# Four graph layers on one core: the tail of an attention group spread by tables, and the last layer's products and sums in another order and on another engine

## The chip, the cores and the metric

The kernel runs on one core of a Trainium2 chip. The metric is device time in microseconds (us) of one execution. Engines: TensorE (PE; its weight loads PEld), VectorE (DVE), ScalarE (ACT), GpSimd (POOL) and the queue of SyncE (SP), which issues most of the DMAs.

## The reference, cut to what matters

Four residual layers over 4096 nodes of 256 features, all with the same 0/1 matrix `adj` (4096 x 4096). The change touches the end of the third and the fourth.

```
h = relu(layernorm(x));  x = x + L0(h, adj)      # A @ (h W + b) / column degree
h = relu(layernorm(x));  x = x + L1(h, adj)      # normalized adjacency, relu
h = relu(layernorm(x));  x = x + L2(h, adj)      # attention
   h2 = h @ W; sim = norm(h2) @ norm(h2).T
   out = softmax(sim + log(adj + 1e-8)) @ h2 + bias
h = relu(layernorm(x));  x = x + L3(h, adj)
   head = adj / sqrt(rowsum(adj)); inc = adj + head
   out = (inc @ h) / rowsum(inc)
```

## The kernel before

**Attention.** The 32 row tiles of 128 rows form 8 groups of 4 (`GB`, `NG`). Only one triangle of the score matrix is computed. Group g takes `NB - g*GB` steps, 32 for group 0, down to 8 for group 6 and 4 for group 7; `order` lists the steps, `opens[g]` is a group's first step, and the first four steps of a group are its diagonal ones, which are narrower. A step has two halves: `weights`/`weights_low` (DVE L950, L957) with `exps` and `weights_high` (ACT L1385, L1391) make the weights for the step's own rows, and `mirror` (PE transposes L1663), `mirror_weights`/`mirror_low` (DVE L976, L985) with `mirror_high` (ACT L1398) make those of the mirrored block. PE multiplies both with the values (L1613, L1614, L1644, L1675), and the next step's transpose waits until `mirror_weights` has emptied its bank. `add_mirror` (L996) and at a group's end four `group_sum` (L1008) add up results.

**The tail of a group.** `group_tail(g, i)`, i = 0 to 16 (`TAIL = 17`), turns a finished group into the operands of the last layer: 0 the denominators (L1018, L1020), 1 to 4 the residuals (L1024), 5 to 8 statistics (L1029, L1032), 9 the variances (L1035), then a root on POOL (L626), 10 the shift (L1039). Then for each of the group's two pairs of tiles, k = 2g and 2g + 1: `next_rows` on ACT (L1407, L1410), `make_sums` (11 and 14; DVE L1055, L1056, L1058), `plain_low` (12 and 15; L1063), `sums_high` on ACT (L1415, L1417) and `sums_low` (13 and 16; L1069, L1071), which counts `lo3_done`. `tail_at(n)` hands out the items of group g - 1 over group g's steps: 1 a step in long groups, 2 in groups of 16 and 12 steps, 3 in groups 6 and 7.

**The last layer.** It is a product of 2 x 2 blocks done with seven products instead of eight (`FACTORS`, `multiply`, PE L1714). There are 16 output pairs n; each has seven products, m = 0 to 6, of 16 matmuls each over the pairs k of tiles, so 1792 matmuls in all. The factors are bitwise differences of adjacency blocks (`dif1`, `dif2`, `dif5`, `dif6`, `dif7`, `edge_mask`, `sign`), full-width DVE instructions of 2048 words here called bulk ones. For the first three pairs, products 0 to 2 run k by k as `lo3_done` lets them; then `last_four(n)` does products 3 to 6. ACT copies products 0 to 3 from PSUM (L1456, L1459; `copied`), POOL makes two differences (L630, L632; `side_done`), DVE reads product 4 in `first_differences` (L1152 to L1157; `tiles_step`) and the rest in `two_tiles` (L1164 to L1178; `epi_done3`), ACT and SP store the tiles (L397).

Product 6 is written to the bank from which `first_differences` still reads product 4, which is why it waits:

```
                pe.wait_ge(sem["tiles_step"], 8 * n + 2)
                pe.wait_ge(sem["dif7_done"], made(p))
```

Of the kernel before, what the change touches and what calls it, by code (L numbers as in the profile page):

```python
# [4 lines left out]
P = 128  # L5
# [44 lines left out]
def gnn_kernel(nc, x, adj, w0, b0, w1, w2, bias2, out):  # L50
# [3 lines left out]
    GB = 4  # L54
# [12 lines left out]
    with ExitStack() as ctx:  # L67
# [335 lines left out]
        def _(sp):  # L403
# [109 lines left out]
        def _(pool):  # L513
# [113 lines left out]
            for n in range(NB // 2):  # L627
                pool.wait_ge(sem["copied"], 4 * n + 2)
                since(pool, sem["tiles_step"], 8 * n)
                nc.gpsimd.tensor_tensor(rows_a[:, :, P:D], copies[1], copies[0], ALU.subtract).then_inc(sem["side_done"], 1)  # L630
                pool.wait_ge(sem["copied"], 4 * n + 4)
                nc.gpsimd.tensor_tensor(rows_b[:, :, 0:P], copies[3], copies[2], ALU.subtract).then_inc(sem["side_done"], 1)  # L632
# [3 lines left out]
        def _(dve):  # L636
# [457 lines left out]
            def dif5(p, r=None):  # L1094

                if p > 1:
                    dve.wait_ge(sem["products_done"], 4 * GB * (p - 1))
# [5 lines left out]
            def dif1(p):  # L1103

                if p > 1:
                    dve.wait_ge(sem["products_done"], 4 * GB * (p - 1))
# [39 lines left out]
            def first_differences(n):  # L1146


                dve.wait_ge(sem["products_done"], 4 * n + 2)
                dve.wait_ge(sem["copied"], 4 * n + 4)  # L1150
                since(dve, sem["tiles_step"], 8 * n)
                nc.vector.tensor_tensor(rows_b[:, :, P:D], halves_of(n, 4), copies[3], ALU.subtract).then_inc(sem["tiles_step"], 1)  # L1152
                nc.vector.tensor_tensor(rows_a[:, :, 0:P], halves_of(n, 4), copies[2], ALU.subtract).then_inc(sem["tiles_step"], 1)  # L1153
                dve.wait_ge(sem["tiles_step"], 8 * n + 1)
                nc.vector.tensor_tensor(rows_b[:, :, P:D], rows_b[:, :, P:D], copies[0], ALU.subtract).then_inc(sem["tiles_step"], 1)
                dve.wait_ge(sem["tiles_step"], 8 * n + 2)
                nc.vector.tensor_tensor(rows_a[:, :, 0:P], rows_a[:, :, 0:P], copies[1], ALU.subtract).then_inc(sem["tiles_step"], 1)  # L1157

            def two_tiles(n):

                k_a, k_b = rows_of(n)
                dve.wait_ge(sem["products_done"], 4 * n + 3)
                dve.wait_ge(sem["tiles_step"], 8 * n + 3)
                nc.vector.tensor_tensor(rows_b[:, :, P:D], rows_b[:, :, P:D], halves_of(n, 5), ALU.subtract).then_inc(sem["tiles_step"], 1)  # L1164
                dve.wait_ge(sem["side_done"], 2 * n + 2)
                dve.wait_ge(sem["tiles_step"], 8 * n + 5)
                since(dve, sem["epi_done3"], 2 * n)
                nc.vector.tensor_tensor(xn[1], rows_b[:, 0, :], rows_b[:, 1, :], ALU.add).then_inc(sem["tiles_step"], 1)  # L1168
                dve.wait_ge(sem["tiles_step"], 8 * n + 6)
                nc.vector.scalar_tensor_tensor(xs[:, k_b, :], xn[1], f3[:, k_b:k_b + 1], xs[:, k_b, :],  # L1170
                                               ALU.mult, ALU.add).then_inc(sem["epi_done3"], 1)
                dve.wait_ge(sem["products_done"], 4 * n + 4)
                dve.wait_ge(sem["tiles_step"], 8 * n + 4)
                nc.vector.tensor_tensor(rows_a[:, :, 0:P], rows_a[:, :, 0:P], halves_of(n, 6), ALU.subtract).then_inc(sem["tiles_step"], 1)  # L1174
                dve.wait_ge(sem["tiles_step"], 8 * n + 7)
                nc.vector.tensor_tensor(xn[0], rows_a[:, 0, :], rows_a[:, 1, :], ALU.add).then_inc(sem["tiles_step"], 1)  # L1176
                dve.wait_ge(sem["tiles_step"], 8 * n + 8)
                nc.vector.scalar_tensor_tensor(xs[:, k_a, :], xn[0], f3[:, k_a:k_a + 1], xs[:, k_a, :],  # L1178
# [4 lines left out]
            for n in range(NS):  # L1183
# [25 lines left out]
                for i in tail_at(n):  # L1209
                    group_tail(order[n][0] - 1, i)  # L1210
                if n + 1 < NS and mirrored[n + 1]:
                    mirror_weights(n + 1)
            for i in range(5):
                group_tail(NG - 1, i)
            group_tail(NG - 2, 12)
            for i in range(5, 7):
                group_tail(NG - 1, i)
            group_tail(NG - 2, 13)
            for i in range(7, 10):
                group_tail(NG - 1, i)  # L1220
            group_tail(NG - 2, 14)
            group_tail(NG - 1, 10)
            group_tail(NG - 2, 15)
            group_tail(NG - 2, 16)
            for i in range(11, TAIL):
                group_tail(NG - 1, i)
            dve.wait_ge(sem["t_done"], n_mirrored[NS])
            dif2(0)
# [5 lines left out]
            for n in range(NB // 2):  # L1234
# [20 lines left out]
                first_differences(n)  # L1255
# [13 lines left out]
        def _(act):  # L1269
# [159 lines left out]
            for n in range(NS):  # L1429
# [12 lines left out]
                for i in tail_at(n):  # L1442
                    group_tail(order[n][0] - 1, i)
                if n + 1 < NS and mirrored[n + 1]:
                    mirror_high(n + 1)
            for i in range(tail_at(NS - 1)[-1] + 1, TAIL):
# [4 lines left out]
            for n in range(NB // 2):  # L1451
                act.wait_ge(sem["three_done"], n + 1)
                since(act, sem["tiles_step"], 8 * (n - 1) + 4)
                since(act, sem["side_done"], 2 * n)
                for j in range(2):
                    nc.scalar.activation(copies[j], halves_of(n, j), ACT.Copy).then_inc(sem["copied"], 1)  # L1456
                act.wait_ge(sem["products_done"], 4 * n + 1)
# [9 lines left out]
        def _(pe):  # L1467
# [241 lines left out]
            def multiply(n, m, k):  # L1709
# [14 lines left out]
            def last_four(n):  # L1724
# [71 lines left out]
```

## Time and profile before

| what | value |
|---|---|
| median of 3 runs | 1375.94 us (1373.32 to 1377.07) |
| the profiled execution's own time | 1374.71 us |
| its span | 1372.9 us, mean granted TensorE clock 0.99 |
| PE busy | 1317.1 us (96%) |
| DVE busy | 1004.9 us (73%) |
| ACT busy, POOL busy | 554.6 us, 156.3 us |
| last layer on PE | from 1160.75 to 1368.9 us of the span |

Durations come from the profiled execution. DVE is not the engine with the most work, but where PE waits it is DVE for which it waits, so the reader should look at stretches, not at the shares.

### The profile page before, as it was taken

To read this page: it belongs to the slowest core of one execution; us is meant where nothing else is said; L and a number is where in the kernel's file an instruction comes from. 1 tells how busy PE (TensorE), PEld (TensorE's weight loads), DVE (VectorE), ACT (ScalarE), POOL (GpSimd) and SP (SyncE) were. 2 spreads that over 40 slices of the span, in tenths; PEclk is the share of its full clock that TensorE was granted. 3 is DMA by queue.
4 is the path that set the end of the run, shared out by engine and by line. 5 is a ranking of instruction groups with operands and counts; after the bars stand their busy time and mean duration, and the time that the engine had idled before them with its cause. 6 is when DMAs were issued, how large, how long until landed. Compare 5 with 4: busy or idle time off the path is not lost. (4 is left out here: it accounts for less than half of the span.)

```text
span 1372.9 us, 26517 instructions
## 1 busy us (share of the span) xinstructions
PE 1317.1 (96%) x9996; PEld 996.8 (73%) x9996; DVE 1004.9 (73%) x2022; ACT 554.6 (40%) x1320; POOL 156.3 (11%) x225
## 2 busy tenths in 40 slices
PE   4899999989999999999999999999999998899998
PEld 3688888864555555567777777777777776688887
DVE  6899898958355555567787887768787878886753
ACT  3587545626222322344434544544545544211100
POOL 1000000012322222210000000000000000122111
PEclk8999999999999999999999999999999999999999
DMA  9999999720211120300120110111101101451500
GB/s 240 270 325 335 387 398 372 277 66 16 62 63 53 56 62 1 108 24 32 32 63 24 32 32 24 32 39 32 32 24 32 32 9 48 115 132 39 147 24 24
DMA packets 82573, 141.18 MB, mean 103 GB/s; under 512 B 8720, under 2 KB 50704, under 8 KB 82448
## 3 DMA queue, kind: packets, MB, share of 16 engines
q1 hardware_dynamic: 79376, 137.39, 31.7%
q10 hardware_dynamic: 3072, 2.10, 0.5%
q8 instruction: 81, 1.33, 0.4%
q14 instruction: 44, 0.36, 0.1%
HBM read 118.49 MB, written 20.97 MB: 102 GB/s over the span
## 5 line engine op out<-in xcount | busy, mean ns | idle before, releaser
L1476 PE MATMUL ps<-val_hi,ring 128*128 128x257 f16 x1024 | 226.5, 274 | 0.0
L1477 PE MATMUL ps<-val_lo,ring 128*128 128x256 f16 x1024 | 226.4, 273 | 0.0
L1514 PE MATMUL ps<-ring,acc 128*128 128x512 fp8e4 x512 | 194.1, 379 | 5.3 <-DVE acc L841 5.3
L1627 PE MATMUL ps<-hnt 128*128 128x512 f16 (+3 forms) x864 | 197.6, 365 | 0.0
L1515 PE MATMUL ps<-ring,acc 128*128 128x512 fp8e4 x512 | 194.0, 379 | 0.0
L1398 ACT ACTIVATE ring<-ring 128x512 f16<-128x512 f32 (+2 forms) x133 | 79.3, 596 | 229.1 <-DVE ring L976 228.8
L704 DVE STREAM_TRANSPOSE ring<-acc 128x1024 uint8<-128x1024 uint8 x128 | 151.3, 1218 | 24.4 <-DMA acc<-in_adj 24.3
L976 DVE SCALAR_TENSOR_TENSOR ring<-ring,ps 128x512 f32<-128x512 fp8e4 (+2 forms) x133 | 85.7, 644 | 95.0 <-PE ps L1663 94.7
L1613 PE MATMUL ps<-val_hi,hs 128*128 128x257 f16 x534 | 146.0, 273 | 0.3 <-DVE hs L957 0.3
L1644 PE MATMUL ps<-val_hi,hs 128*128 128x257 f16 x534 | 145.8, 273 | 0.0
L1614 PE MATMUL ps<-val_lo,hs 128*128 128x256 f16 x534 | 145.7, 273 | 0.0
L1613 PE MATMUL ps<-val_hi,ring 128*128 128x257 f16 x490 | 134.5, 275 | 5.5 <-DVE ring L985 3.1
L1278 ACT ACTIVATE hnt<-ring 128x512 bf16<-128x512 uint8 (+1 forms) x192 | 115.2, 601 | 60.1 <-DVE ring L704 60.1
L1675 PE MATMUL ps<-val_hi,ring 128*128 128x257 f16 x490 | 133.5, 272 | 0.0
L1614 PE MATMUL ps<-val_lo,ring 128*128 128x256 f16 x490 | 132.8, 271 | 0.0
L1627 PEld LDWEIGHTS ps<-hnt 128*128 128x128 f16 x864 | 83.6, 98 | 64.5 <-issue 1.1
L1477 PEld LDWEIGHTS ps<-val_lo,ring 128*128 128x128 fp8e4 x1024 | 100.5, 98 | 14.6 <-issue 0.6
L1476 PEld LDWEIGHTS ps<-val_hi,ring 128*128 128x128 fp8e4 x1024 | 100.5, 98 | 13.1
L1385 ACT ACTIVATE ring<-ps 128x512 f32<-128x512 f32 (+2 forms) x144 | 81.0, 563 | 56.9 <-PE ps L1627 56.1
L957 DVE SCALAR_TENSOR_TENSOR hs<-ring,hs 128x512 f16<-128x512 f32 (+2 forms) x144 | 93.1, 647 | 10.6 <-ACT hs L1391 10.6
L985 DVE SCALAR_TENSOR_TENSOR ring<-ring 128x512 f16<-128x512 f32 (+2 forms) x133 | 86.4, 650 | 14.9 <-ACT ring L1398 3.5
L1391 ACT ACTIVATE hs<-ring 128x512 f16<-128x512 f32 (+2 forms) x144 | 86.1, 598 | 22.1 <-DVE ring L950 22.1
(215 smaller groups left out, 2294.5 us busy)
## 6 DMA issues: line engine op xcount, KB each, us to landing
acc<-in_adj SPq DMA_DIRECT2D x256, 256.0 KB, 7.7
at_dram<-ring SPq DMA_DIRECT2D x32, 512.0 KB, 8.7
ring<-at_dram SPq DMA_DIRECT2D x64, 256.0 KB, 2.9
ring<-at_dram SPq DMA_DIRECT2D x24, 512.0 KB, 3.9
ring<-at_dram SPq DMA_DIRECT2D x9, 1024.0 KB, 9.3
val_lo<-at_dram SPq DMA_DIRECT2D x4, 1024.0 KB, 10.7
xs<-in_x SPq DMA_DIRECT2D x12, 256.0 KB, 11.1
val_hi<-at_dram SPq DMA_DIRECT2D x3, 1024.0 KB, 8.9
```

Of the source, the lines that this page charges most:

```text
L704: nc.vector.transpose(dst, src).then_inc(sem["tr_done"], 1)
L957: nc.vector.scalar_tensor_tensor(lo1[n % 2][:, k:GW], p1[n % 2][:, k:GW], PSC, hi1[n % 2][:, k:GW], ALU.mult, ALU.subtract).then_inc(sem[" ...
L1278: nc.scalar.activation(junk[n % 4][:, 0:width], at_bits[g % 4][:, t, 0:width], ACT.Copy, accum_out=part[g % 2][:, t:t + 1]).then_inc(sem[" ...
L1476: nc.tensor.matmul(ps[:, k % 8, 0:D + 1], lhs, val_hi0[:, t, 0:D + 1], start=(t == 0), stop=False)
L1477: last = nc.tensor.matmul(ps[:, k % 8, 0:D], lhs, val_lo0[:, t, :], start=False, stop=(t == NB - 1))
L1514: nc.tensor.matmul(ps[:, bank + c, :], g_hi[:, t, c * P:(c + 1) * P], src, start=(t == 0), stop=False)
L1515: last = nc.tensor.matmul(ps[:, bank + c, :], g_lo[:, t, c * P:(c + 1) * P], src, start=False, stop=(t == NB - 1))
L1613: nc.tensor.matmul(ps[:, bank, 0:n], lhs, hi[:, t, 0:n], start=start, stop=False)
L1614: return nc.tensor.matmul(ps[:, bank, 0:D], lhs, lo[:, t, :], start=False, stop=stop)
L1627: last = nc.tensor.matmul(ps[:, 4 + n % 2, k:GW], hnt[:, a, c, j * P:(j + 1) * P], hnt[:, b, c, g * GW + k:(g + 1) * GW], start=(c == 0 an ...
L1644: last = nc.tensor.matmul(ps[:, b, 0:D + 1], lo1[n % 2][:, b * P:(b + 1) * P], val_hi0[:, j, 0:D + 1], start=False, stop=(j == NB - 1 if g ...
L1675: last = nc.tensor.matmul(ps[:, bank, 0:D + 1], lo2[m % 2][:, b * P:(b + 1) * P], val_hi0[:, g * GB + b, 0:D + 1], start=False, stop=(b == ...
```

## The change

`tail_at` reads tables of (item: step of the next group) and may hand out the tail of more than one group in a step; ACT has its own tables, in which items stand a step or more from DVE's. After the last step, items of groups 6 and 7 and `dif2(0)` are interleaved anew. In the last layer product 3 of the first three pairs is multiplied over k = 0 to 11 right behind products 0 to 2, and with them for k = 12 to 15; ACT also copies product 4; POOL makes six instructions a pair instead of two, and `first_differences` is gone from DVE; products 5 and 6 share a bank. Rows and copies have a second buffer each by the parity of n.

```diff
-        def tail_at(n):
-
-            g = order[n][0]
-            length, a = NB - g * GB, n - opens[g]
-            per = 1 if length >= TAIL else 2 if 2 * length >= TAIL else 3
-            return range(a * per, min(TAIL, (a + 1) * per)) if g > 0 else range(0)
+        WIDE = {0: 0, 1: 0, 2: 1, 3: 1, 4: 2, 5: 2, 6: 3, 7: 4, 8: 5, 9: 5, 10: 6, 11: 8, 12: 8, 13: 10, 14: 11, 15: 11, 16: 13}
+        CLOSE = {0: 0, 1: 0, 2: 0, 3: 1, 4: 1, 5: 1, 6: 2, 7: 2, 8: 2, 9: 2, 10: 3, 11: 5, 12: 5, 13: 6, 14: 7, 15: 7, 16: 8}
+        CLOSE_ACT = {10: 4, 12: 6, 13: 6, 15: 8}
+        FINAL = {0: 0, 1: 0, 2: 0, 3: 1, 4: 1, 5: 2, 6: 2, 7: 3, 8: 3}
...
+            for g in range(NG - 1):
+                length = NB - (g + 1) * GB
+                if length > GB:
+                    steps = (WIDE_ACT if act else WIDE) if length > 2 * GB else (CLOSE_ACT if act else CLOSE)
+                else:
+                    steps = {} if act else FINAL
+                found += [(g, i) for i, s in steps.items() if opens[g + 1] + s == n]
...
+            pe.wait_ge(sem["difs_done"], 1)
+            for n in range(3):
+                for k in range(12):
+                    multiply(n, 3, k)
             for k in range(12, NB // 2):
                 pe.wait_ge(sem["lo3_done"], k + 1)
...
             def last_three(n):
 
                 p = n // GB
-                pe.wait_ge(sem["difs_done"], 3 * p + (2 if p > 0 else 1))
-                for k in range(NB // 2):
-                    last = multiply(n, 3, k)
-                last.then_inc(sem["products_done"], 1)
-                since(pe, sem["tiles_step"], 8 * (n - 1) + 7)
+                since(pe, sem["copied"], 5 * n)
                 pe.wait_ge(sem["difs_done"], 3 * p + 2)
...
-                since(pe, sem["tiles_step"], 8 * (n - 1) + 5)
+                since(pe, sem["tiles_step"], 4 * (n - 1) + 2)
...
-                pe.wait_ge(sem["tiles_step"], 8 * n + 2)
                 pe.wait_ge(sem["dif7_done"], made(p))
...
+                act.wait_ge(sem["products_done"], products(n, 1))
+                since(act, sem["side_done"], 6 * n)
+                nc.scalar.activation(copies[4], halves_of(n, 4), ACT.Copy).then_inc(sem["copied"], 1)
...
+                nc.gpsimd.tensor_tensor(b[:, :, P:D], copies[3], copies[0], ALU.add).then_inc(sem["side_done"], 1)
+                nc.gpsimd.tensor_tensor(a[:, :, 0:P], copies[2], copies[1], ALU.add).then_inc(sem["side_done"], 1)
+                pool.wait_ge(sem["copied"], 5 * n + 5)
+                pool.wait_ge(sem["side_done"], 6 * n + 3)
+                nc.gpsimd.tensor_tensor(b[:, :, P:D], copies[4], b[:, :, P:D], ALU.subtract).then_inc(sem["side_done"], 1)
+                pool.wait_ge(sem["side_done"], 6 * n + 4)
+                nc.gpsimd.tensor_tensor(a[:, :, 0:P], copies[4], a[:, :, 0:P], ALU.subtract).then_inc(sem["side_done"], 1)
```

On DVE, in steps 3 and 4 of group 6, items 9, 10 and 11 of group 5 stood ahead of `mirror_weights` (L976). Before:

```order
L985 SCALAR_TENSOR_TENSOR ring<-ring 128x128 [waits hi2_done]
L957 SCALAR_TENSOR_TENSOR hs<-ring,hs 128x512 [waits hi1_done]
L1035 TENSOR_SCALAR small<-small 128x4 [waits stats3_done]
L1039 SCALAR_TENSOR_TENSOR small<-small 128x4 [waits rstd3_ready]
L1055 TENSOR_TENSOR w_all<-misc 128x256 [waits lo3_done,h3_done]
L1056 SCALAR_TENSOR_TENSOR w_all<-misc 128x256
L1058 TENSOR_TENSOR w_all<-misc 128x128
L976 SCALAR_TENSOR_TENSOR ring<-ring,ps 128x512 [waits t_done,lo2_done,c2_loaded0]
```

The same place of the changed kernel, where L1002 is `mirror_weights`, L1061 item 9 and L1065 item 10 (its line numbers are 26 higher here):

```order
L1061 TENSOR_SCALAR small<-small 128x4 [waits stats3_done]
L1002 SCALAR_TENSOR_TENSOR ring<-ring,ps 128x128 [waits t_done,lo2_done,c1_loaded0]
L976 SCALAR_TENSOR_TENSOR ring<-ring 128x512 [waits exp_done,lo1_done,c1_loaded1]
L1011 SCALAR_TENSOR_TENSOR ring<-ring 128x128 [waits hi2_done]
L983 SCALAR_TENSOR_TENSOR hs<-ring,hs 128x512 [waits hi1_done]
L1065 SCALAR_TENSOR_TENSOR small<-small 128x4 [waits rstd3_ready]
L1002 SCALAR_TENSOR_TENSOR ring<-ring,ps 128x512 [waits t_done,lo2_done,c2_loaded0]
```

Item 9 has moved one step ahead, and item 11 two steps back, out of these rows.

On DVE, where group 6 ends and group 7 opens, nothing of a tail stood between the four `group_sum` and `mirror_weights`. Before:

```order
L1008 TENSOR_TENSOR acc<-acc,ps 128x257 [waits acc_added,pv1_done] x4
L976 SCALAR_TENSOR_TENSOR ring<-ring,ps 128x384 [waits t_done,lo2_done,c1_loaded2]
L950 SCALAR_TENSOR_TENSOR ring<-ring 128x128 [waits exp_done,lo1_done]
L985 SCALAR_TENSOR_TENSOR ring<-ring 128x384 [waits hi2_done]
L957 SCALAR_TENSOR_TENSOR hs<-ring,hs 128x128 [waits hi1_done]
L996 TENSOR_TENSOR acc<-acc,ps 128x257 [waits acc_added,pv2_done]
L1018 RECIPROCAL small<-acc 128x4 [waits x3_done,group_out]
```

The changed kernel there (L1034 is `group_sum`, L1081 to L1084 item 14, L1089 item 15, L1095 and L1097 item 16 of group 5):

```order
L1034 TENSOR_TENSOR acc<-acc,ps 128x257 [waits acc_added,pv1_done] x4
L1081 TENSOR_TENSOR w_all<-misc 128x256 [waits lo3_done,h3_done]
L1082 SCALAR_TENSOR_TENSOR w_all<-misc 128x256
L1084 TENSOR_TENSOR w_all<-misc 128x128
L1089 TENSOR_TENSOR acc<-misc,acc 128x2x128 [waits hi3_done]
L1002 SCALAR_TENSOR_TENSOR ring<-ring,ps 128x384 [waits t_done,lo2_done,c1_loaded2]
L976 SCALAR_TENSOR_TENSOR ring<-ring 128x128 [waits exp_done,lo1_done]
L1011 SCALAR_TENSOR_TENSOR ring<-ring 128x384 [waits hi2_done]
L983 SCALAR_TENSOR_TENSOR hs<-ring,hs 128x128 [waits hi1_done]
L1022 TENSOR_TENSOR acc<-acc,ps 128x257 [waits acc_added,pv2_done]
L1095 TENSOR_TENSOR hnt<-w_all,hnt 128x4x128 [waits sums_high]
L1097 TENSOR_TENSOR acc<-w_all,acc 128x128
```

Items 14, 15 and 16 now stand in this stretch.

On GpSimd, one output pair had two instructions. Before:

```order
L630 TENSOR_TENSOR hs<-w_all 128x2x128 [waits copied]
L632 TENSOR_TENSOR hs<-w_all 128x2x128 [waits copied]
```

In the changed kernel it has six:

```order
L649 TENSOR_TENSOR hs<-w_all 128x2x128 [waits copied]
L651 TENSOR_TENSOR hs<-w_all 128x2x128 [waits copied]
L652 TENSOR_TENSOR hs<-w_all 128x2x128
L653 TENSOR_TENSOR hs<-w_all 128x2x128
L656 TENSOR_TENSOR hs<-misc,hs 128x2x128 [waits side_done,copied]
L658 TENSOR_TENSOR hs<-misc,hs 128x2x128 [waits side_done]
```

The last two take what `first_differences` did on DVE, from ACT's copy of product 4.

## Rows read from the trace of the kernel before

**Rows 1.** The page: engine line (busy us, share, instructions).
```profile
PE 1317.1 (96%) x9996; PEld 996.8 (73%) x9996; DVE 1004.9 (73%) x2022; ACT 554.6 (40%) x1320; POOL 156.3 (11%) x225
```
**Rows 2.** Who PE waited for, whole span: us in total, times, longest.
```profile
PE ps L1714 <- DVE acc L1071: 3.1, 3, 1.9
...
PE ps L1714 <- DVE hs L1153: 2.9, 5, 1.0
```
**Rows 3.** The same for the stretch 600 to 1100 us.
```profile
PE ps L1613 <- DVE acc L996: 0.9, 2, 0.4
```
**Rows 4.** Busy us by stretch; PEclk is the granted clock.
```profile
1116.01:1148.45 32.44, 27.50 (x217) 20.69 (x215) 26.91 (x68) 15.70 (x33) 1.01 (x1) 1.00 0.01 1
1148.45:1161.00 12.55, 9.75 (x81) 7.37 (x80) 10.19 (x32) 3.07 (x8) 0.00 (x0) 1.00 0.01 2
```
**Rows 5.** PE in order of time, groups 6 and 7: start, us.
```profile
1125.12 0.28 PE L1613 MATMUL ps<-val_hi,ring 128*128 128x257 f16 x1 [0.51 <-DVE ring L985]
...
1133.46 0.63 PE L1663 MATMUL ps<-ident_f,ring 128*128 128x128 f32 x4 [2.18 <-DVE ring L976]
1134.76 0.28 PE L1613 MATMUL ps<-val_hi,ring 128*128 128x257 f16 x1 [0.67 <-DVE ring L985]
...
1140.88 0.27 PE L1613 MATMUL ps<-val_hi,ring 128*128 128x257 f16 x1 [1.58 <-DVE acc L996]
...
1160.40 0.28 PE L1613 MATMUL ps<-val_hi,ring 128*128 128x257 f16 x1 [1.35 <-DVE ring L985]
```
**Rows 6.** DVE in order of time, group 6, steps 3 and 4.
```profile
1130.43 0.17 DVE L1039 SCALAR_TENSOR_TENSOR small<-small 128x4 f32<-128x4 f32 x1 [1.12 <-POOL small L626]
1131.76 0.42 DVE L1055 TENSOR_TENSOR w_all<-misc 128x256 f32<-128x256 f32 x1 [1.16 <-ACT misc L1407]
...
1132.63 0.68 DVE L976 SCALAR_TENSOR_TENSOR ring<-ring,ps 128x512 f32<-128x512 fp8e4 x1
```
**Rows 7.** DVE in order of time, from group 6 into group 7.
```profile
1148.45 1.41 DVE L1008 TENSOR_TENSOR acc<-acc,ps 128x257 f32<-128x257 f32 x4
1149.78 0.55 DVE L976 SCALAR_TENSOR_TENSOR ring<-ring,ps 128x384 f32<-128x384 fp8e4 x1
...
1153.19 0.55 DVE L950 SCALAR_TENSOR_TENSOR ring<-ring 128x384 f32<-128x384 fp8e4 x1
```
**Rows 8.** DVE in order of time, after the attention.
```profile
1162.34 0.16 DVE L1035 TENSOR_SCALAR small<-small 128x4 f32<-128x4 f32 x1
...
1176.89 0.28 DVE L1071 TENSOR_TENSOR acc<-w_all,acc 128x128 f16<-128x128 f32 x1
...
1179.73 0.29 DVE L1071 TENSOR_TENSOR acc<-w_all,acc 128x128 f16<-128x128 f32 x1
1179.93 2.29 DVE L1117 TENSOR_TENSOR ring<-ring 128x2048 int32<-128x2048 int32 x1
...
1184.98 2.29 DVE L1124 TENSOR_TENSOR ring<-ring 128x2048 int32<-128x2048 int32 x1
```
**Rows 9.** The chain that ended last: a stretch of 400 matmuls of the last layer.
```profile
1268.39 43.88 PE ps L1714 x400
```
**Rows 10.** POOL in order of time: two instructions of pairs 1 and 3.
```profile
1195.92 0.73 POOL L632 TENSOR_TENSOR hs<-w_all 128x256 f32<-128x256 f32 x1
...
1213.22 2.65 POOL L630 TENSOR_TENSOR hs<-w_all 128x256 f32<-128x256 f32 x1 [7.89 <-ACT w_all L1456]
```
**Rows 11.** DVE in order of time, beside the second of them.
```profile
1213.01 2.28 DVE L1108 SCALAR_TENSOR_TENSOR ring<-val_hi 128x2048 int32<-128x2048 int32 x1
1215.21 2.81 DVE L1117 TENSOR_TENSOR ring<-val_lo,val_hi 128x2048 int32<-128x2048 int32 x1
```
**Rows 12.** ACT in order of time, between pairs 0 and 1.
```profile
1192.22 2.15 ACTq L397 DMA_DIRECT2D out<-xs  x4
1194.50 0.66 ACT L1456 ACTIVATE w_all<-ps 128x256 f32<-128x256 f32 x2 [8.79 <-DVE xs L1178]
```
**Rows 13.** Busy us and granted clock (the 0.50) while the last pairs of tiles arrive.
```profile
1180.00:1182.00 2.00, 1.92 (x9) 1.20 (x9) 2.00 (x2) 0.66 (x2) 0.33 (x1) 0.50 0.00 0
```

More of the change, by code:

```diff
@@ L1144, in prepare @@
                     dif7(0, r)
[L1146 to L1157, printed above, removed]
@@ L1174, in two_tiles @@
[L1174 to L1178, printed above, removed]
+                a, b = rows_a[n % 2], rows_b[n % 2]
@@ new lines, in two_tiles @@
+                dve.wait_ge(sem["products_done"], products(n, 2 if n == LAST else 3))
+                dve.wait_ge(sem["side_done"], 6 * n + 5)
+                nc.vector.tensor_tensor(b[:, :, P:D], b[:, :, P:D], halves_of(n, 5), ALU.subtract).then_inc(sem["tiles_step"], 1)
+                dve.wait_ge(sem["tiles_step"], 4 * n + 1)
+                if n < LAST:
+                    dve.wait_ge(sem["side_done"], 6 * n + 6)
+                    nc.vector.tensor_tensor(a[:, :, 0:P], a[:, :, 0:P], halves_of(n, 6), ALU.subtract).then_inc(sem["tiles_step"], 1)
@@ new lines, in two_tiles @@
+                nc.vector.tensor_tensor(b[:, 0, :], b[:, 0, :], b[:, 1, :], ALU.add).then_inc(sem["tiles_step"], 1)
+                dve.wait_ge(sem["tiles_step"], 4 * n + (3 if n < LAST else 2))
+                nc.vector.scalar_tensor_tensor(xs[:, k_b, :], b[:, 0, :], f3[:, k_b:k_b + 1], xs[:, k_b, :],
+                                               ALU.mult, ALU.add).then_inc(sem["epi_done3"], 1)
+                if n == LAST:
+                    dve.wait_ge(sem["products_done"], products(n, 3))
+                    dve.wait_ge(sem["side_done"], 6 * n + 6)
+                    nc.vector.tensor_tensor(a[:, :, 0:P], a[:, :, 0:P], halves_of(n, 6), ALU.subtract).then_inc(sem["tiles_step"], 1)
+                    dve.wait_ge(sem["tiles_step"], 4 * n + 3)
@@ L1179, in two_tiles @@
+                nc.vector.tensor_tensor(a[:, 0, :], a[:, 0, :], a[:, 1, :], ALU.add).then_inc(sem["tiles_step"], 1)
+                dve.wait_ge(sem["tiles_step"], 4 * n + 4)
+                nc.vector.scalar_tensor_tensor(xs[:, k_a, :], a[:, 0, :], f3[:, k_a:k_a + 1], xs[:, k_a, :],
                                                ALU.mult, ALU.add).then_inc(sem["epi_done3"], 1)
@@ L1208, in _ @@
                         group_sum(order[n][0], b)
-                for i in tail_at(n):
-                    group_tail(order[n][0] - 1, i)
+                for g, i in tail_at(n):
+                    group_tail(g, i)
                 if n + 1 < NS and mirrored[n + 1]:
                     mirror_weights(n + 1)
+            group_tail(NG - 2, 9)
             for i in range(5):
                 group_tail(NG - 1, i)
+            group_tail(NG - 2, 10)
+            for i in range(5, 8):
+                group_tail(NG - 1, i)
+            group_tail(NG - 2, 11)
             group_tail(NG - 2, 12)
[L1216 to L1221, printed above, removed]
+            group_tail(NG - 1, 8)
+            group_tail(NG - 1, 9)
+            dve.wait_ge(sem["t_done"], n_mirrored[NS])
+            dif2(0)
             group_tail(NG - 1, 10)
-            group_tail(NG - 2, 15)
-            group_tail(NG - 2, 16)
+            for i in range(13, TAIL):
+                group_tail(NG - 2, i)
             for i in range(11, TAIL):
                 group_tail(NG - 1, i)
-            dve.wait_ge(sem["t_done"], n_mirrored[NS])
-            dif2(0)
             dif1(0)
@@ L1441, in _ @@
                     exps(n + 2)
-                for i in tail_at(n):
-                    group_tail(order[n][0] - 1, i)
+                for g, i in tail_at(n, act=True):
+                    group_tail(g, i)
                 if n + 1 < NS and mirrored[n + 1]:
                     mirror_high(n + 1)
-            for i in range(tail_at(NS - 1)[-1] + 1, TAIL):
+            for i in range(TAIL):
                 group_tail(NG - 2, i)
@@ L1772, in _ @@
                 last.then_inc(sem["three_done"], 1)
-                last_four(n)
+                pe.wait_ge(sem["difs_done"], 3 * (n // GB) + (2 if n >= GB else 1))
+                for k in range(NB // 2):
+                    last = multiply(n, 3, k)
+                last.then_inc(sem["products_done"], 1)
+                last_three(n)
 _INS = ['x', 'adj', 'L0_gnn_W', 'L0_gnn_b', 'L1_gnn_weight', 'L2_gnn_weight', 'L2_gnn_bias']
```

64 lines of the change are left out of this document (32 added, 32 removed).

## The prediction, as it was made before the changed kernel had run

> **What bounds the kernel now.** The page first: PE is busy for 1317.1 of 1372.9 us [rows 1], so only its gaps and the stretches of low clock can be won; no matmul is removed. Then the list of who waited for whom, for PE: from 600 to 1100 us it lost 0.9 us in two waits [rows 3], though a tail runs beside every group there. The gaps this change can reach lie behind 1116 us. By stretches, group 6 lasts 32.44 us with PE busy 27.50 and DVE 26.91, group 7 12.55 us with 9.75 and 10.19 [rows 4]: DVE has as much to do as PE, and wherever it waits, PE waits soon. In order of time PE stands still for 0.51, 2.18, 0.67 and 1.58 us in group 6 and ends group 7 behind a wait of 1.35 [rows 5]; its last attention matmuls end at 1160.75. Then comes the last layer, to 1368.9: 208.15 us. Its 1792 matmuls cost 0.1095 us each (400 in 43.88 us, less the 0.16 by which the last one's pipeline overhangs, [rows 9]), 196.2 us in all. So 11.95 us are lost, behind `lo3_done` (3.1 us of waits), behind `first_differences` (2.9), some smaller ones [rows 2], and at half clock: the granted clock is 0.50, the 1.2 GHz level, at 1180 to 1182, after PE had stood idle between the last pairs of tiles [rows 13].
>
> **Long groups.** The tables put at most two items into a step, as in the groups of 16 and 12 steps before, whose only waits are those of [rows 3]; none has a wait between DVE and ACT, since ACT's items stand a step ahead. I take the 0.9 us as won; the bounds are 0.9 and nothing.
>
> **Group 6.** Before, item 10 waits 1.12 us for POOL and item 11 1.16 us for ACT, and item 11 itself takes 0.87, from its start to L976's [rows 6]; this makes L976 late and gives the 2.18 us, the later crowd gives the 0.67 and the 1.58. The new order has item 9 a step earlier, item 10 behind other work and item 11 two steps on: 4.43 us would go. But the group before now leaves something. Items 14 and 15 of group 4 stand between the `group_sum` and L976: a 256-wide DVE instruction lets the next start 0.33 us later (four in 1.33 us, [rows 7]), so 0.87 + 0.34 = 1.2 us. Item 16 comes in step 1: a 512-wide and a 128-wide instruction, 0.9. The first part is half hidden (0.4 us of new wait on PE), and both make L985 late where it already costs 0.51 [rows 5]: that wait becomes 2.2. So PE is 2.1 us late in step 3 and then finds L976 ready: 4.43 - 2.1, and 0.5 because DVE's last step no longer lags behind PE there: 2.85 us won. Bounds: 4.9 if that late L985 is hidden, 1.5 if item 13, which stands in the same step as ACT's item 12, waits longer than the 0.6 us I count.
>
> **Group 7.** Here DVE is the bound (10.19 us busy beside PE's 9.75, [rows 4]). Between the `group_sum` and L950 of step 2, 4.7 us later before [rows 7], now stand 0.6 (the wait for item 13), 1.2 (14 and 15) and 0.9 with a 0.5 us wait for ACT (16): 3.2 us. Two statistics items of 0.54 move behind the group, which returns 1.1. So the attention ends 2.1 us later after group 7's start than before: a loss of 2.1; bounds 3.2 and 0.5. The attention as a whole: -0.9 - 2.85 + 2.1 = **-1.65 us**.
>
> **Between attention and the first pairs.** Times from the end of attention's matmuls. Before, item 9 starts at +1.6 [rows 8] and two waits of POOL and ACT follow, of the size of [rows 6]; the last pair of tiles arrives at +19.3, `dif6` (L1124) ends at +26.5 [rows 8]. Now two statistics items (1.1) come first, the 2.3 us of waits are filled, and `dif2` (2.29) stands before item 13. POOL's root for group 7 then runs beside `dif2`; I add 0.65 us for that. From the third item 13 on, the ping-pong of DVE and ACT costs 2.85 us a pair of tiles as before (L1071 at 1176.89 and 1179.73, [rows 8]). So the last pair of tiles arrives at +21.2, 1.9 us later, `dif1` ends at +24.0 and `dif6` at +26.2. PE has 144 matmuls instead of 108 ahead (15.8 us) and 12 a pair after them, so its three waits become one, of 1.55 us, before the last; then 1.45 for `dif1` and 0.65 for `dif6`.
>
> **GpSimd's six instructions.** One takes 0.73 us alone; beside back-to-back bulk work of DVE it took 2.65, while L1108 ran 2.28 and the next L1117 was stretched to 2.81 [rows 10, 11]. I read it so: POOL gets through one instruction per bulk one. Alone six take 4.2 us, so copies 0.7 + POOL 4.2 + DVE 0.9 to `tiles_step` and 0.9 to the first tile + 2.15 of store issues on ACT [rows 12] make about 9.1 us a pair. That is inside the 12.25 us of PE from pair 3 on, but pairs 0 to 2 have only three products left, 5.25 us. Pair 0 has `dif1`, `dif6` and `edge_mask` beside it: POOL is done at +31.6. Following the chain, PE waits 0.35 before product 5 of pair 1, 1.3 before product 4 and 2.1 before product 5 of pair 2: pair 2 ends at +44.2, where 336 matmuls alone would end at +36.8. Pair 3 has four bulk instructions beside POOL; `two_tiles(3)` ends at +66.1, `dif7` of the next group of pairs at +68.4, and product 6 of pair 4 waits 1.5 us. At the later groups of pairs the copies come early, and the 0.5 us waits for `first_differences` there go. In sum 7.4 + 1.5 = 8.9 us lost instead of 11.95: **-3.05 us**, the same three instructions and stores after the last matmul. The bounds of a POOL instruction, 0.73 and 2.65, make this -5.5 and, if all of pairs 0 to 3 take the larger, +2.
>
> The Trainium skill (GPSIMD Engine Reference, 8. Key points) says that GpSimd shares its SBUF interfaces with VectorE and contends with instructions of two SBUF inputs or in a 2-port mode. By it the six additions to POOL are the dangerous part; the trace agrees, 2.65 instead of 0.73 us [rows 10].
>
> **The sum.** 1374.71 - 1.65 - 3.05 = 1370.0 for the profiled execution, which is 1.2 us below the median of the three runs; by that median 1371.2, so I say 1371. What a measurement of this kernel can tell from no change is about 0.3%, 4.1 us: under 1371.8 is faster.
>
> **The rivals.** (1) The forecast, 1368.8 to 1373.3: 50%. (2) More is won: the extra items at the two group borders are hidden, as DVE work is in the long groups (+2.1 and +2.1 gone), 1366.8; for it speaks that PE's queue runs ahead, against it that DVE already has 10.19 us in 12.55 [rows 4]. 20%. (3) Less: the attention gives back all it wins (+1.65), because an item waits for ACT at a border, and the clock falls to half behind the 1.55 + 1.45 us of waits, as it did before [rows 13]; that costs up to 3.4 us, of which the chain of pairs 0 to 2 hides half: 1371.2 + 1.65 + 1.7 = 1374.5, within 0.3%. 23%. (4) Slower: POOL becomes the bound. The chain of 9.1 us passes PE's 12.25 when its instructions take over 0.73 + 3.1/6 = 1.25 us on average; with four bulk ones at 2.1 us more each it is 17.5. It decides if this happens at each of the three borders between groups of four pairs and is not made up there: 3 x 5.25, less the 3.05, gives 1384. Against it: only pair 3 has all four bulk instructions beside its POOL work. 7%.
>
> From the cases: the forecast's interval lies two thirds under 1371.8, so faster 0.31 + 0.20 = 0.51, within 0.3% 0.19 + 0.23 = 0.42, slower 0.07. The range 1366 to 1376.5 leaves out a tenth at each side.
>
> **What would show it.** In the profile after: no wait of PE on L1002 near 1131 us and one of about 2 us on L1011 a few us earlier; the stretch of group 7 longer by about 2 us; DVE without POOL and ACT waits behind the attention; PE's first long wait in the last layer only before the last pair of tiles; POOL instructions of 2 to 2.8 us beside bulk work and 0.7 elsewhere; waits before products 4 and 5 of pairs 1 and 2, none from pair 5 on. Wrong would be: a border that costs 3 us or nothing, a POOL share that makes pair 3 or 7 late by more than 3 us, or a longer low clock.

## The result, and the profile after

The changed kernel takes **1370.27 us** (median of 7 runs, 1365.32 to 1372.03) where the kernel before takes 1374.41 (7 runs on the same chip); the ratio is **0.996, 95% interval 0.9945 to 0.9974**. The profiled execution took 1367.61 us (span 1365.8), 7.1 less than the profiled one of before. The page, as in [rows 1]:

```profile
PE 1312.9 (96%) x9996; PEld 995.4 (73%) x9996; DVE 983.8 (72%) x1958; ACT 558.6 (41%) x1336; POOL 215.2 (16%) x289
```

64 DVE instructions went and 64 POOL ones came. From the starts of the four `group_sum` in the trace the 7.10 us divide so: 0.53 ahead of the attention (code that the change doesn't touch, so chance), groups 0 to 3 alike to 0.06, group 4 62.34 to 61.76, group 5 44.88 to 44.28, group 6 -2.45, group 7 +1.19, and the last layer on PE 208.14 to 203.97, -4.17. So the attention gave 2.4 us and the last layer 4.2, 6.6 us in all; the two medians are 4.1 us apart. Busy us by stretch, groups 6 and 7, as in [rows 4]:

```profile
1114.34:1144.33 29.99, 27.76 (x217) 20.69 (x215) 26.67 (x68) 15.36 (x33) 1.01 (x1) 1.00 0.01 2
1144.33:1158.07 13.74, 9.70 (x78) 7.31 (x79) 11.24 (x34) 3.67 (x10) 0.00 (x0) 1.00 0.01 2
```

PE in order of time, against [rows 5]: its waits in group 6 and the longest of group 7, where four more (0.29, 0.28, 0.52, 0.82) stand around it. The 2.18 and the 1.58 are gone; a late start of step 3 has come:

```profile
1118.63 0.28 PE L1631 MATMUL ps<-val_hi,ring 128*128 128x257 f16 x1 [0.28 <-DVE ring L1011]
1124.65 0.30 PE L1681 MATMUL ps<-ident_f,ring 128*128 128x128 f32 x1 [1.37 <-DVE ring L1002]
1125.47 0.28 PE L1631 MATMUL ps<-val_hi,ring 128*128 128x257 f16 x1 [0.52 <-DVE ring L1011]
...
1153.13 0.28 PE L1631 MATMUL ps<-val_hi,hs 128*128 128x257 f16 x1 [2.15 <-DVE hs L983]
```

DVE, against [rows 6, 7]: item 10 no longer waits; of group 5's tail, item 13 (L1095 at 1140.59) waits 0.63 us for ACT while still in group 6, and item 16 (the same line at 1149.29) 0.20 in group 7; `weights` of step 2 starts 7.05 us after the `group_sum` instead of 4.74:

```profile
1129.72 0.16 DVE L1065 SCALAR_TENSOR_TENSOR small<-small 128x4 f32<-128x4 f32 x1
1129.80 0.68 DVE L1002 SCALAR_TENSOR_TENSOR ring<-ring,ps 128x512 f32<-128x512 fp8e4 x1
...
1140.59 0.69 DVE L1095 TENSOR_TENSOR hnt<-w_all,hnt 128x512 f16<-128x512 f32 x1 [0.63 <-ACT acc L1433]
...
1144.33 1.41 DVE L1034 TENSOR_TENSOR acc<-acc,ps 128x257 f32<-128x257 f32 x4
...
1149.29 0.69 DVE L1095 TENSOR_TENSOR hnt<-w_all,hnt 128x512 f16<-128x512 f32 x1 [0.20 <-ACT acc L1433]
...
1151.38 0.55 DVE L976 SCALAR_TENSOR_TENSOR ring<-ring 128x384 f32<-128x384 fp8e4 x1
```

The last layer: all waits of PE in it, in order of time, where [rows 2] had `first_differences` (L1153) five times. It begins at 1157.81:

```profile
1179.01 0.28 PE L1732 MATMUL ps<-hnt,ring 128*128 128x256 f16 x1 [1.36 <-DVE acc L1097]
1181.22 1.93 PE L1732 MATMUL ps<-acc,ring 128*128 128x256 f16 x16 [0.72 <-DVE ring L1134]
1183.95 3.67 PE L1732 MATMUL ps<-hnt,ring 128*128 128x256 f16 x32 [0.80 <-DVE ring L1150]
1189.84 3.67 PE L1732 MATMUL ps<-hnt,ring 128*128 128x256 f16 x32 [0.47 <-DVE hs L1182]
1194.13 1.93 PE L1732 MATMUL ps<-acc,ring 128*128 128x256 f16 x16 [0.62 <-ACT misc L1477]
1198.28 5.41 PE L1732 MATMUL ps<-hnt,ring 128*128 128x256 f16 x48 [2.22 <-DVE misc L1182]
1225.29 1.92 PE L1732 MATMUL ps<-hnt,val_lo 128*128 128x256 f16 x16 [0.63 <-DVE val_lo L1157]
```

6.82 us in seven waits; from pair 5 on there is none. POOL, against [rows 10], and DVE beside it, against [rows 11]:

```profile
1166.59 3.02 POOL L644 TENSOR_TENSOR small<-small 128x4 f32<-128x4 f32 x1 [4.71 <-DVE small L1061]
1180.29 1.46 POOL L649 TENSOR_TENSOR hs<-w_all 128x256 f32<-128x256 f32 x1 [10.68 <-ACT w_all L1471]
1181.71 2.77 POOL L651 TENSOR_TENSOR hs<-w_all 128x256 f32<-128x256 f32 x1
1184.44 2.77 POOL L652 TENSOR_TENSOR hs<-w_all 128x256 f32<-128x256 f32 x1
1187.17 0.72 POOL L653 TENSOR_TENSOR hs<-w_all 128x256 f32<-128x256 f32 x1
```

```profile
1178.87 2.29 DVE L1134 SCALAR_TENSOR_TENSOR ring<-ring 128x2048 int32<-128x2048 int32 x1
1181.19 2.70 DVE L1150 TENSOR_TENSOR ring<-ring 128x2048 int32<-128x2048 int32 x1
1183.81 2.81 DVE L1111 SCALAR_TENSOR_TENSOR val_hi<-val_hi 128x2048 int32<-128x2048 int32 x1
```

While DVE runs bulk instructions back to back, POOL gets through one instruction for each, and the bulk ones stretch from 2.29 to 2.70 or 2.81; as soon as DVE stops, POOL is at 0.72 again. So the six instructions of pair 0 took 9.0 us from the first start to the last end, those of pair 1, beside the end of one bulk instruction, 4.4. It holds even for POOL's root of 128x4 elements: 3.02 beside `dif2` and 1.01 alone.

### The profile page after: what moved, and what is told of

The parts are those of the page before. It is cut to its first block, busy times and chain, and to the rows that moved or that the text cites. A ratio compares the mean times of both kernels' runs of the same rounds, so it can differ in the third digit from the quotient of the medians.

```text
span 1365.8 us, 26517 instructions
## 1 busy us (share of the span) xinstructions
PE 1312.9 (96%) x9996; PEld 995.4 (73%) x9996; DVE 983.8 (72%) x1958; ACT 558.6 (41%) x1336; POOL 215.2 (16%) x289
## 4 chain that ended last, share of the span: by engine, by line
PE 84%; DVE 7%; POOL 2%; SPq 2%; issue 2%; ACT 1%; DMA 1%; ACTq 0%; DVEq 0%
PE ps L1645 12%; PE ps L1732 10%; PE ps L1631 8%; PE ps L1532 8%; PE ps L1533 8%; PE ps L1632 8%; PE ps L1494 7%; PE ps L1495 7%; PE ps L1662 4%; PE ps L1681 4%; PE ps L1693 4%; DVE ring L730 1%; SPq L399 1%; DMA acc<-in_adj 1%; SPq L404 1%
## 5 line engine op out<-in xcount | busy, mean ns | idle before, releaser
L1002 DVE SCALAR_TENSOR_TENSOR ring<-ring,ps 128x512 f32<-128x512 fp8e4 (+2 forms) x133 | 85.7, 644 | 97.1 <-PE ps L1681 96.5
L1011 DVE SCALAR_TENSOR_TENSOR ring<-ring 128x512 f16<-128x512 f32 (+2 forms) x133 | 86.4, 650 | 15.2 <-ACT ring L1414 3.6
## 6 DMA issues: line engine op xcount, KB each, us to landing
val_lo<-at_dram SPq DMA_DIRECT2D x4, 1024.0 KB, 10.5
```

## The experiments

The whole time scatters by some 7 us from execution to execution, and mostly with the mean granted clock (the changed kernel took 1365.32 us at 0.994 and 1372.03 at 0.989), so edits of 1 to 2 us are read in stages of the profile: the length of groups 6 and 7, and that of the last layer from PE's first product matmul to its last. 196.2 us of the layer is matmuls.

**The tables, out and alone.** The changed kernel with the old `tail_at` and the old order behind the attention:

```diff
-                    steps = (WIDE_ACT if act else WIDE) if length > 2 * GB else (CLOSE_ACT if act else CLOSE)
...
+            per = 1 if length >= TAIL else 2 if 2 * length >= TAIL else 3
+            return [(g - 1, i) for i in range(a * per, min(TAIL, (a + 1) * per))] if g > 0 else []
```

> The changed kernel with the old rule for the tail (1, 2 or 3 items a step) and so with items 9 to 11 of group 6 before the end again; the last layer as changed. If the tables win by taking DVE's waits for POOL and ACT out of group 6: group 6 is 2.4 us longer than in the changed kernel (32.4 instead of 30.0 us), group 7 1.2 us shorter (12.5 instead of 13.7), attention's matmuls end 2.4 us later, the last layer is 204 us within 1, the whole 2 to 3 us slower than the changed kernel. Rival, that the tables only shift work from the attention into the stretch behind it: the last layer is 2 to 3 us shorter and the whole is the same within 1 us.

And the kernel before with nothing but the new tables and the new order behind the attention:

```diff
-                for i in tail_at(n):
-                    group_tail(order[n][0] - 1, i)
+                for g, i in tail_at(n):
+                    group_tail(g, i)
```

> The kernel before with the new tables and the new order of the items behind the attention (the whole of DVE's difference 2 at their end, as before); last layer, copies and sums as before. If attention and last layer are won separately: group 6 about 30.0 us, group 7 13.7, attention 2.4 us shorter, and the last layer about 207 us instead of 208.15, since the last pair of tiles arrives 1 us earlier without the waits for POOL and ACT; 3 to 3.5 us faster than before. Rival, that what the attention gives is lost again behind it, because two statistics items moved there: last layer 210 us, no gain.

Measured: old tables 1370.48 us (0.9971, 0.9956 to 0.9987), groups 6 and 7 32.45 and 12.56, layer 204.08. New tables alone 1372.04 us (0.9978, 0.9959 to 0.9998), 29.98 and 13.75, layer 208.01. The two halves add up and don't touch each other: the tables are worth 2.4 us in the attention and nothing behind it (204.08 against 203.97, 208.01 against 208.14). Earlier last pairs of tiles were not to be had: counted from the end of the attention's matmuls, they came at +21.28 with the old tables and at +21.14 with the new, both with `dif2` ahead of them, and with `dif2` behind them at +19.27 in the kernel before and at +19.12 with the tables alone, where 1 us earlier and a layer of 207 us had been expected. DVE's waits behind the attention did shrink, from 4.07 to 2.80 us, but the two statistics items that moved there cost 1.1 us, and a wait of 1.12 for the root stayed.

**Product 3 first, out and alone.** The multiplying of product 3 ahead is called the lead here. First the changed kernel without it:

```diff
-            for n in range(3):
-                for k in range(12):
-                    multiply(n, 3, k)
...
+                for k in range(NB // 2):
+                    last = multiply(n, 3, k)
```

> The changed kernel without product 3 ahead: the first three pairs multiply three products over all 16 pairs of tiles, product 3 follows for each pair of outputs as before. If the lead is worth its 36 matmuls (3.9 us), the last layer is 4 us longer, 208 us. If the first pairs are bound by the chain ACT copies, POOL sums, DVE, ACT stores, product 3 merely fills the waits behind the attention or those of the chain, and the lead is worth 0 to 1 us as long as the clock stays up; if the granted clock then falls to half for about 7 us, as in the kernel before, up to 3 us more, 205 to 207 us.

Measured: 1368.39 us (0.9955, 0.9938 to 0.9971), layer 204.33, 0.36 us longer than with the lead. PE now waits before each of the last four pairs of tiles, and its clock falls to the 1.2 GHz level for some 10 us. Busy us and granted clock (0.51) there:

```profile
1173.00:1183.00 10.00, 7.81 (x36) 4.92 (x37) 8.67 (x16) 4.84 (x12) 1.13 (x1) 0.51 0.36 104
```

The lost lead and the lower clock together cost next to nothing, where 205 to 207 us had been expected if the clock fell: all waits of PE are those four, 3.88 us in sum, and behind them there is none, because pairs 0 to 2 are bound by the chain over ACT, POOL and DVE, for which a slower PE arrives in time.

Then the lead and the early `dif2` with the sums of before (old tables, `first_differences` on DVE, two sums on POOL):

```diff
-                nc.gpsimd.tensor_tensor(b[:, :, P:D], copies[3], copies[0], ALU.add).then_inc(sem["side_done"], 1)
...
+                dve.wait_ge(sem["products_done"], products(n, 1))
...
+                pe.wait_ge(sem["tiles_step"], 8 * n + 2)
```

> The kernel before, with old tables and old sums (two on POOL, four on DVE), but with product 3 of the first three pairs multiplied first and dif2 ahead of the last items: the other half of the last layer's change. If the sums are what shortens the last layer, since TensorE no longer waits for DVE before each product 6: 207 to 208 us as before (208.1), though TensorE's waits for the last pairs of tiles shrink from 3.1 to about 1.5 us and the low clock goes. Rival, that filling those waits and keeping the clock up is the gain: 204 to 205 us.

Measured: 1374.54 us (0.9996, 0.9978 to 1.0013), layer 208.05: all of the gain in the layer is gone. In PE's waits `first_differences` (L1158) is back, and the last wait for tiles (L1179), before product 4 of pair 2, is 2.65 us; the 16 matmuls behind it ran at the lower clock, 3.41 us instead of 1.93:

```profile
1194.21 1.93 PE L1719 MATMUL ps<-acc,ring 128*128 128x256 f16 x16 [1.58 <-DVE hs L1179]
1198.32 1.92 PE L1719 MATMUL ps<-hnt,ring 128*128 128x256 f16 x16 [0.44 <-DVE hs L1158]
1202.89 3.41 PE L1719 MATMUL ps<-acc,ring 128*128 128x256 f16 x16 [2.65 <-DVE hs L1179]
1220.57 1.92 PE L1719 MATMUL ps<-hnt,ring 128*128 128x256 f16 x16 [0.29 <-DVE hs L1158]
...
1270.21 1.92 PE L1719 MATMUL ps<-hnt,val_lo 128*128 128x256 f16 x16 [0.54 <-DVE hs L1158]
```

Without that 1.5 us it would be 206.6 at the least (an estimate: the waits behind it could have grown). So the new sums are worth 2.6 to 4.1 us, and the lead at most 0.4 on top of them. With the old sums the lead and the early `dif2` moved waits into pairs 0 to 2 and gave 0.1 us as measured, 1.5 at most without the lower clock. "The new sums" are four edits that came in together, and no run takes them apart (one further down moves two of the sums back): the sums on GpSimd, ACT's copy of product 4, the bank shared by products 5 and 6, and the second buffers.

Could the layer's gain be the clock instead? The kernel before has 6.8 us at the 1.2 GHz level while the last pairs of tiles arrive, the changed kernel none. But the kernel with the tables alone has only 3.4 us there, and its layer is as long, 208.01 against 208.14: its waits sum up to 8.65 us where the kernel before has 7.36. What the clock gives back there, the waits take.

**The stores one pair later.** What binds pairs 0 to 2? ACT issues a pair's stores (1.81 us, [rows 12] had 2.15) ahead of the next pair's copies. Here it issues them behind those copies:

```diff
-                for half, k in enumerate(reversed(rows_of(n))):
-                    act.wait_ge(sem["epi_done3"], 2 * n + half + 1)
+                for m in ([n - 1] if n > 0 else []) + ([n] if n == LAST else []):
+                    for half, k in enumerate(reversed(rows_of(m))):
+                        act.wait_ge(sem["epi_done3"], 2 * m + half + 1)
```

> The changed kernel with ACT issuing the stores of a pair behind the copies of the next one; the last pair's stores at the end as before. If the wait for DVE's tiles and 2.15 us of store issues on ACT are what makes the copies of pairs 1 and 2 late, PE's waits before product 4 of pair 2 (0.62 us) and before its product 5 (2.22 us) go, perhaps the 0.63 us of pair 4 too: 2.8 to 3.4 us faster than the changed kernel, last layer 201 us. Rival, that POOL's six sums a pair are the bound there: the waits stay, within 0.5 us of the changed kernel.

Measured: 1367.26 us (0.9945, 0.9923 to 0.9967), layer 201.99, -1.98. ACT copies pair 1 as soon as POOL has left the buffers of pair 0 (L653), where the changed kernel's ACT stood behind the stores. First this kernel, then the changed one:

```profile
1189.06 0.66 ACT L1471 ACTIVATE w_all<-ps 128x256 f32<-128x256 f32 x2 [4.42 <-POOL hs L653]
...
1192.20 2.58 ACTq L415 DMA_DIRECT2D out<-xs  x4
```

```profile
1190.67 1.81 ACTq L415 DMA_DIRECT2D out<-xs  x4
1192.58 0.66 ACT L1471 ACTIVATE w_all<-ps 128x256 f32<-128x256 f32 x2 [9.02 <-issue]
```

The waits of 0.62 (copy of product 4) and 0.63 (`dif7`) fell to 0 and 0.20, that of 2.22 to 1.46. The chain copies, POOL, tiles, stores is what binds there, as the prediction had it; but 2.8 to 3.4 us had been expected, with the 2.22 gone. What stays of it stands behind POOL's last sum of pair 1, which took 2.77 us beside a mask (L1111, 2.81).

**`dif2` behind the third item 13.** Next the places where a bulk instruction holds POOL, one by one. First the root:

```diff
+            group_tail(NG - 2, 13)
             dve.wait_ge(sem["t_done"], n_mirrored[NS])
             dif2(0)
```

> The changed kernel with DVE's bulk instruction dif2(0) behind item 13 of group 6 instead of ahead of it. In the changed kernel POOL's root for group 7 took 3.02 us beside dif2 and DVE then waited 0.90 us for it. If a bulk instruction holds POOL off: the root runs beside item 13 in about 1.1 us, the wait goes, the last pair of tiles and with it the chain of the first pairs come 0.8 us earlier; last layer 203.2 instead of 204.0 us. Rival, that TensorE then waits for dif2 instead (its first 108 matmuls end 11.8 us into the layer, dif2 about then) and nothing is won: 204.0.

Measured: 1367.69 us (0.9952, 0.9935 to 0.997), layer 202.93, -1.04. The root takes 1.38 us instead of 3.02, DVE doesn't wait for it, the last pair of tiles comes at +20.11 instead of +21.14, and PE's wait for it is 0.35 instead of 1.36. POOL:

```profile
1165.99 1.38 POOL L644 TENSOR_TENSOR small<-small 128x4 f32<-128x4 f32 x1 [4.71 <-DVE small L1061]
```

**The mask behind the tiles of pair 0.** Then the third bulk instruction beside pair 0's sums:

```diff
-                if n == 0:
-                    edge_mask(1, "a11")
...
                 two_tiles(n)
+                if n == 0:
+                    edge_mask(1, "a11")
```

> The changed kernel with the mask of the next adjacency block (bulk, 2.8 us) behind the tiles of pair 0 instead of ahead of them. If a bulk instruction holds POOL off: POOL's third sum of pair 0 takes 0.72 instead of 2.77 us, the sums of pair 0 are done 2 us earlier (29.4 us into the layer), the waits of 0.47 and 0.62 us go; but two bulk instructions now stand before the tiles of pair 1 and one of them falls beside its sums, so the wait before product 5 of pair 2 stays or grows by up to 1 us: last layer 203 to 204.5 us. Rival, that POOL is merely slow with six instructions: the third sum stays at 2.8 us and nothing moves.

Measured: 1369.63 us (0.9963, 0.9943 to 0.9984), layer 205.62, +1.65, outside the 203 to 204.5 expected. POOL and PE:

```profile
1183.07 0.72 POOL L652 TENSOR_TENSOR hs<-w_all 128x256 f32<-128x256 f32 x1
...
1191.68 2.77 POOL L651 TENSOR_TENSOR w_all<-w_all 128x256 f32<-128x256 f32 x1
```

```profile
1197.75 6.99 PE L1732 MATMUL ps<-hnt,ring 128*128 128x256 f16 x48 [4.26 <-DVE misc L1182]
```

Pair 0's L652 is down to 0.72, but the two masks now stand ahead of pair 1's tiles, where one of them holds POOL's L651. The waits add up to 7.08 us, 0.26 more than in the changed kernel, so the collision only moved. Nearly all of the 1.65 us is the clock: 48 matmuls took 6.99 us instead of 5.41, 1.58 more, behind a wait of 4.26.

**Four sums on GpSimd instead of six.** The kernel with the stores later, and the last two sums back on DVE:

```diff
-                nc.gpsimd.tensor_tensor(b[:, :, P:D], copies[4], b[:, :, P:D], ALU.subtract).then_inc(sem["side_done"], 1)
-                nc.gpsimd.tensor_tensor(a[:, :, 0:P], copies[4], a[:, :, 0:P], ALU.subtract).then_inc(sem["side_done"], 1)
...
+                nc.vector.tensor_tensor(b[:, :, P:D], copies[4], b[:, :, P:D], ALU.subtract).then_inc(sem["tiles_step"], 1)
+                nc.vector.tensor_tensor(a[:, :, 0:P], copies[4], a[:, :, 0:P], ALU.subtract).then_inc(sem["tiles_step"], 1)
```

> The changed kernel with the stores of ACT one pair late (as in the run on that, last layer 202.0 us) and the last two of POOL's six sums on DVE (0.42 us each there). If POOL's time beside the bulk instructions is what is left of the chain of the first pairs (waits of 0.47, 1.46 and 0.20 us): they shrink to under 0.5 us in sum, last layer 200.3 us. Rival, that DVE is by now as late as POOL: 202 us within 0.4.

Measured: 1366.06 us (0.9941, 0.9921 to 0.996), layer 201.83 against 201.99: no difference, where 200.3 was the forecast. DVE is by then as late as POOL was, and pays for the neighbourhood too: beside POOL's instructions a 256-wide one takes 0.94 us instead of 0.42.

```profile
1194.84 0.94 DVE L1173 TENSOR_TENSOR w_all<-misc,w_all 128x256 f32<-128x256 f32 x1
1195.70 0.94 DVE L1175 TENSOR_TENSOR misc<-misc 128x256 f32<-128x256 f32 x1
1196.57 0.41 DVE L1178 TENSOR_TENSOR w_all<-w_all,ps 128x256 f32<-128x256 f32 x1
```

**The best of them.** Stores later and `dif2` later, with six sums and with four on GpSimd; the diffs are those above.

> The two edits of e4_stores_late and e5_dif2_later in one kernel: ScalarE issues a pair's two stores one pair later, and the second difference of group 6 stands behind its item 13. The whole computation is done. Measured so far against the changed kernel's last layer of 203.97 us on TensorE: 201.99 (-1.98) with the stores later, 202.93 (-1.04) with the second difference later. Theory A, the two lie in different places (the stores hold ScalarE's copies of pairs 0 and 1, the second difference holds GpSimd's root and the sums ahead of the layer), so they add up: 200.9, whole kernel about 1366.0 us. Theory B, both shorten one chain up to the tiles of pair 0 and the longer of the two is all that shows: 202.0, no better than the stores alone. The attention stages stand as in the changed kernel (29.98 and 13.74 us for groups 6 and 7) where the clock stays at 0.9 and above.

> The edits of e6_both with two of the six product sums of a pair back on VectorE, as in e10_four_on_pool. The whole computation is done. e10_four_on_pool measured 201.83 us of last layer where e4_stores_late, the same with six sums on GpSimd, measured 201.99. Theory A, with the root of the middle and the bulk instructions moved apart, four sums on GpSimd are as good as six: 200.8, within 0.3 us of e6_both. Theory B, VectorE, which now carries two more instructions of 0.42 to 0.94 us a pair, is the later one once the second difference stands behind item 13: 201.5 or more, and e6_both is the better of the two.

Measured: six sums **1364.86 us (0.9933, 0.991 to 0.9957)**, layer 200.93, waits 4.0 us: the two edits add up to the -3.0 us of theory A, and it has the shortest layer and the lowest median measured here, though its interval overlaps those of the stores alone and of four sums. Four sums: 1366.95 us (0.9966, 0.9945 to 0.9986), layer 202.49 with the same sum of waits, 4.2. Neither theory's 200.8 or 201.5 names what happened: behind a wait of 2.33 us its 48 matmuls took 7.08 us instead of 5.41. Without this 1.67 it is 200.8, so in the order of the work the two are alike; whether four sums bring the lower clock on more often, one profile each can't say. The rows of PE, six sums and then four:

```profile
1197.44 5.41 PE L1734 MATMUL ps<-hnt,ring 128*128 128x256 f16 x48 [1.46 <-DVE misc L1182]
```

```profile
1196.38 7.08 PE L1733 MATMUL ps<-hnt,ring 128*128 128x256 f16 x48 [2.33 <-DVE misc L1181]
```

## Why the prediction came out as it did

The whole time was forecast as 1371.0 and measured as 1370.27, with the mechanisms named. That it came so close is in part luck: the stages were forecast to give 4.7 us and gave 6.6, while the medians, with their scatter, lie 4.1 apart. The terms missed in both directions: group 6 gave less than forecast, group 7 took less, and the last layer gave more. The forecast for the profiled execution was 1370.0, and it took 1367.61, 0.53 of it by chance ahead of the attention, 0.75 in the attention and 1.12 in the last layer.

- **Long groups**: -0.9 forecast, -1.2 measured (0.58 and 0.60 in groups 4 and 5). The two waits were 0.43 and 0.44; a wait is counted from the end of the last matmul, 0.16 us later than the next one could have started, so each costs that much more than its row says. PE waits no more between 600 and 1100 us, against [rows 3].
- **Group 6**: -2.85 forecast, -2.45 measured. The four gaps of 4.94 us became three of 2.17. The new wait of about 2.2 us on L1011 came as 1.37 on L1002 and 0.52 on L1011. The 0.5 us for DVE's last step was too much: item 13's wait of 0.63 lies just there.
- **Group 7**: +2.1 forecast, +1.19 measured. This is the term that was built wrongly: item 13's 0.6 us wait for ACT was counted in group 7, though it lies in group 6 (1140.59, before the `group_sum`), and the wait for ACT before item 16 was 0.20 instead of 0.5. The other items stand at their price: 1.2 + 0.9 + 0.2 - 1.1 = 1.2.
- **Attention as a whole**: -1.65 forecast, -2.4 measured; rival 3, by which it gives back what it wins, is out.
- **Between attention and the pairs**: last tiles at +21.2, measured +21.14; `dif6` ended at +26.2, measured +26.08. Inside, the root was 3.02 us and DVE waited 0.90 for it where I had added 0.65, and `dif1` took 2.29, not 2.8, since POOL began only near its end: PE's wait for it was 0.72, not 1.45.
- **The last layer**: -3.05 forecast, -4.17 measured. The waits, forecast and measured: 1.55 and 1.36, 1.45 and 0.72, 0.65 and 0.80, 0.35 and 0.47, 1.3 and 0.62, 2.1 and 2.22, 1.5 and 0.63; 8.9 and 6.82 in all. The 8.9 stood for all that the layer loses against 196.2 us of matmuls, and by that count the loss was 7.77; the rest is the 0.16 us at each wait. All seven are at the places named, and three of them were overpriced by 2.3 us. The last one, because beside pair 3 three bulk instructions held POOL, not four: the first of them, L1126, had run before the copies were there.
- **POOL** became no bound, though rival 4's condition was met: it asked for more than 1.25 us for an average instruction at the three borders between groups of pairs, and at pairs 3, 7 and 11 the average was 1.79, 1.30 and 1.30. What did not follow is the loss of PE. From pair 3's copies to pair 4's it took 14.5 us, more than PE's 12.25, but only 10.5 to pair 5's, so it was made up, and PE has no wait after 1225.29. The rule that the Trainium skill gives (GPSIMD Engine Reference, 8. Key points), contention with VectorE's instructions of two SBUF inputs, is seen where POOL works beside back-to-back bulk instructions, 2.77 instead of 0.72 us. The change that moved work to GpSimd won all the same; that it relieved DVE, the engine for which PE waited, is the likely reason, but was not shown apart from the shared bank and the copy.
- **Low clock**: none in the changed kernel's layer, as the forecast had it, while the kernel before had 0.50 there [rows 13]. It was not the layer's gain: with 3.4 us less of it (the tables alone) the layer stayed at 208.01.
- **What the text left unsaid**: it didn't divide the layer's gain between its causes. The lead of product 3, which looks like the larger edit, is worth 0.4 us at most beside the new sums; the new sums, with their bank, copy and buffers, are the gain.

## What to carry to other kernels

Where TensorE waits until VectorE has read a product, let another engine read it and free its bank: here ScalarE's copy, the shared bank, the second buffers and the sums on GpSimd gave 2.6 to 4.1 us together. How many of the sums GpSimd takes mattered little, since with two of them back on VectorE (stores later) the layer was as long. But look at what stands beside them: each full-width instruction of VectorE let one GpSimd instruction through, so the same six took 9.0 us for pair 0 and 4.4 for pair 1. In a chain across engines look for what only shares a queue with it: stores issued one pair later gave 2.0 us, half of what the whole rebuilt layer gave, and one line of order gave another 1.0. Starting independent matmuls early gave at most 0.4 us, since the pairs behind them wait for other engines anyway.

## What the hardware showed beyond that

- The lower clock doesn't follow from the program alone. With the same instructions and the same three waits in group 6 (0.29, 1.36 and 0.52 us), the kernel with the stores later had it there and in group 7, and the changed kernel did not; group 6 took 31.5 us instead of 29.99. The kernel with the mask behind had it in both places too. Busy us and granted clock (0.69 and 0.57) of the kernel with the stores later:

```profile
1125.00:1130.00 5.00, 5.00 (x26) 2.91 (x25) 3.74 (x13) 1.54 (x3) 1.01 (x1) 0.69 0.00 0
1155.00:1158.00 3.00, 2.48 (x12) 1.64 (x13) 2.40 (x9) 0.90 (x3) 0.00 (x0) 0.57 0.00 0
```

- What it costs depends on who is late. Where PE is fed by a chain of other engines, 10 us of it, and the lost lead with it, cost 0.36; behind the waits of 4.26, 2.33 and 2.65 us, where PE has full work ahead, it cost 1.58, 1.67 and 1.5. Waits of 2.21 to 2.32 us at the same place in four other kernels brought none.
- The contention goes both ways: bulk instructions of DVE 2.29 to 2.81 us, and small ones 0.42 to 0.94.
